# The opening stage of a gated cross-attention and adapter block, its loads and its work put in another order

## Chip, cores and metric

One core of a Trainium2 chip runs the whole kernel. The metric is the device time of one execution in microseconds.

## What is computed

```python
# x: 32 sequences x 64 tokens x 512; ctx has the same shape; 32 query heads, 8 key/value heads, D = 128
def xattn(q_in, ctx, pos, mask, Wq, Wk, Wv, Wo):
    q, k, v = heads(q_in @ Wq), heads(ctx @ Wk), heads(ctx @ Wv)
    q = q * cos[pos] + rotate_half(q) * sin[pos]
    k = k * cos[pos] + rotate_half(k) * sin[pos]
    scores = where(mask == 0, -1e9, q @ k.T / sqrt(D))
    return (softmax(scores) @ v) @ Wo
def ffn(x, A_w, B_w, Wq_w, keys):
    gate = top16_softmax((x @ Wq_w.T) @ keys.T)          # 64 experts of rank 8
    return (x @ A_w.T * repeat(gate, 8)) @ B_w.T * 2
x = x + tanh(g_xattn) * xattn(layernorm(x), ctx, ...)
x = x + tanh(g_ffn) * ffn(layernorm(x), ...)
```

## The kernel before

The 2048 tokens go through in two halves of 1024, each half in two groups of 512 tokens (four tiles of 128). Every large product is made of three (high by high, high by low, low by high parts), so each weight and each activation is split: ScalarE writes the high part, VectorE or GpSimd the low one. One iteration of the attention handles one key/value head with its four query heads in four ticks; a tick is scores, softmax, transposed probabilities and attention for two heads of one group, while the projections of the next tick run between them on TensorE. The opening stage, ahead of the first scores (line 1215), has no such overlap: it loads wkv, the context in four pieces, x, wq and the masks, gathers the rows of the rope table, splits, normalises and turns x tile by tile (line 1042), turns the tables, and makes K0, V0, Q0a and Q0b. Each engine runs its list in program order and waits on semaphores, and the buffers `raw`, `k_rot`, `v_tok`, `q_rot`, `soft` and `prob_t` serve as landing places of the loads, so both the order of the lists and the choice of the places decide when the first scores start. In TensorE's list the opening stage is K0, first tables, V0, the four tiles of the first group, second tables, Q0a, the turn of V0, Q0b and two tiles of the second group.

Of the kernel before, what the change touches and what calls it, by code (L numbers as in the profile page):

```python
# [14 lines left out]
P = 128  # L15
# [26 lines left out]
OPENING = ["K0", "V0", "Q0a", "Q0b"] + SEQ[4:]  # L42
# [32 lines left out]
def flamingo_block(nc, x, ctx_t, mask, pos, gains, wq, wo, wkv, a_t, b_t, router_t, keys_t, rope, ident, out):  # L75
    with ExitStack() as stack:
# [147 lines left out]
        piece_raw = [[raw[:, 1, :], raw[:, 2, :], k_rot_v, v_tok_v]] + [  # L224
            [raw[:, 2, :], raw[:, 2, :], raw[:, 0, :], raw[:, 1, :]]] * 2

        mask_raw = [o.bitcast(I32) for o in (q_rot[:, 0, :], q_rot[:, 1, :], soft_v, prob_t_v)]
# [3 lines left out]
        trig_ps = [[(y_ps[0], y_ps[1]), (soft_ps, proj_ps[2])], [(attn_ps[0], attn_ps[1])] * 2]  # L231
# [38 lines left out]
        def tokens_of(j, t):  # L270
            return resid[:, (j % FFN_GROUPS) * GT + t, :]

# [10 lines left out]
        def _(sp):  # L283
# [61 lines left out]
            sp.dma_start(pos_i[:, :], pos).then_inc(pos_landed, 16)  # L345
            load_piece(0, 0)
            load_piece(0, 1)
            for i in range(2):
                sp.dma_start(resid[:, 2 * i:2 * i + 2, :], x[:, 2 * i:2 * i + 2, :]).then_inc(x_landed[0], 16)
            load_piece(0, 2)  # L350
            load_piece(0, 3)
            sp.wait_ge(piece_lo_ready, 1)
            load_wq(0, 0)
            for i in range(2, 4):
                sp.dma_start(resid[:, 2 * i:2 * i + 2, :], x[:, 2 * i:2 * i + 2, :]).then_inc(x_landed[1], 16)
            sp.wait_ge(piece_lo_ready, 2)
            load_wq(1, 0)
            for part, place_ in enumerate(mask_raw):
                for r in range(2):
                    sp.dma_start(place_[r * S:(r + 1) * S, :], mask[:, part * GROUP:(part + 1) * GROUP]  # L360
                                 ).then_inc(mask_landed[part], 16)
            sp.wait_ge(trig_turned, GROUPS)
            load_wo(0, 0)
            sp.wait_ge(wq_lo_ready[0], 1)
            load_wo(1, 0)
            sp.dma_start(resid[:, TILES:2 * TILES, :], x[:, TILES:2 * TILES, :]).then_inc(x_rest_landed, 16)
            for half in range(HALVES):
                iteration(half * KVH, 1, restart=half == 1)
                with sp.Fori(1, LAST) as g:
                    iteration(half * KVH + g, g + 1)  # L370
                closing_iteration(half * KVH + LAST, half + 1)
# [7 lines left out]
        def _(pool):  # L379
# [41 lines left out]
            def iteration(it, h=None, moments_of=None):  # L421
# [3 lines left out]
                for s in range(TICKS):  # L425
# [15 lines left out]
                    for name in units[1:]:  # L441
                        times_sin(name, owner)
                    if s == 1:
                        wo_part(1, it + 1)
# [22 lines left out]
            gather(0, 0)  # L467
            pool.wait_ge(wkv_lo_ready, 1)
# [3 lines left out]
            inverse_root(0)  # L472
            wq_part(0, 1)
            times_sin("Q0a", 0, opening=True)
            inverse_root(1)
            wq_part(1, 1)
            times_sin("Q0b", 0, opening=True)
            pool.wait_ge(trig_ready, 4)
            for half in range(HALVES):
                if half == 1:  # L480
                    pool.wait_ge(trig_ready, 6)
                iteration(half * KVH, moments_of=half + 1)
# [7 lines left out]
        def _(act):  # L490
# [24 lines left out]
            def turned_hi(j, t):  # L515
# [3 lines left out]
                if j >= 6 and t == 0:  # L519
# [3 lines left out]
                               attn_ps[t % 2][:, :].rearrange("p (c n) -> p c n", c=EC)).then_inc(x_hi_ready, 1)  # L523
# [45 lines left out]
            def iteration(half, it, first=False, closing=False):  # L569
# [3 lines left out]
                for s in range(TICKS):  # L573
# [18 lines left out]
                    if s == 3 and not ending:  # L592
                        wq_part(1, it + 2)
                    if not last:
                        swap(units[1], owner)
                    tables = None
# [54 lines left out]
            piece_part(0, 1)  # L651
            fill_tables(0, 0)
            swap("K0", 0, opening=True)
            piece_part(0, 2)
            piece_part(0, 3)
            lift_values("V0", 0, opening=True)
            turned_hi(0, 0)
            turned_hi(0, 1)
            wq_part(0, 1)
            turned_hi(0, 2)  # L660
            turned_hi(0, 3)
            fill_tables(0, 1)
            swap("Q0a", 0, opening=True)
            wq_part(1, 1)
            swap("Q0b", 0, opening=True)
            turned_hi(1, 0)
            turned_hi(1, 1)
# [28 lines left out]
        def _(dve):  # L696
# [37 lines left out]
            def token_lo(j, t):  # L734
                dve.wait_ge(x_hi_ready, j * GT + t + 1)
                nc.vector.tensor_tensor(x_lo[:, :, x_cols(j, t)],  # L736
                                        attn_ps[t % 2][:, :].rearrange("p (c n) -> p c n", c=EC),
# [113 lines left out]
            def iteration(half, it, first=False, closing=False):  # L851
# [4 lines left out]
                for s in range(TICKS):  # L856
# [32 lines left out]
                    if pair == 0 and not (start and s == 0):  # L889
                        keep_values(it, g)  # L890
                    if not last:
# [17 lines left out]
                    if outputs:  # L909
# [4 lines left out]
                        add_output(done_half, done_it, done_g, 3)  # L914
                    if first and pair == 1:
# [6 lines left out]
                    if last:  # L922
# [10 lines left out]
            dve.wait_ge(wkv_hi_ready, 1)  # L933
            nc.vector.tensor_tensor(flat(wkv_lo), raw[:, 0, :], flat(wkv_hi).bitcast(F32),
                                    ALU.subtract).then_inc(wkv_lo_ready, 1)
            first_piece_lo(0)
            first_piece_lo(1)
            group_stats(0)
            moments(0)
            dve.wait_ge(tanh_ready, 1)  # L940
            nc.vector.tensor_scalar(gate_gain[:, 2:3], gate_gain[:, 1:2], FFN_SCALE, None, ALU.mult).then_inc(gain_ready, 1)
            first_piece_lo(2)
            first_piece_lo(3)
            normalise(0, 0)
            normalise(0, 1)
            dve.wait_ge(trig_ready, 2)
            times_cos("K0", 0, opening=True)
            dve.wait_ge(piece_lo_ready, PIECES)
            add_rotated("K0", 0, opening=True)
# [4 lines left out]
            group_stats(1)  # L954
            token_lo(0, 2)
            token_lo(0, 3)
            moments(1)
# [429 lines left out]
```

## Time and profile before

| | us |
|---|---|
| median of 3 executions | 1244.12 (1243.44 to 1244.47) |
| the profiled execution, its time | 1243.87 |
| the profiled execution, its span in the trace | 1242.0 |
| TensorE busy in the span | 1212.8 (98%) |
| VectorE, ScalarE, GpSimd busy | 755.6, 483.6, 468.5 |
| TensorE busy from 20 to 30, 30 to 40, 40 to 50 us | 5.84, 8.09, 6.01 |
| mean granted clock in the same stretches (share of full) | 0.55, 0.77, 0.58 |
| TensorE waiting in the first 110 us, by releaser | 10.5 low part of the context; 8.0 normalised tiles; 3.4 low part of x; 2.0 rotated queries; 1.2 sine table |

The busy times are of the whole span, and work on several engines overlaps. A wait counts for the time only if nothing else would have held TensorE at that place. From 110 us to 300 us TensorE is busy all the time at the full clock.

### The profile page before, as it was taken

To read this page: it belongs to the slowest core of one execution; us is meant where nothing else is said; L and a number is where in the kernel's file an instruction comes from. 1 tells how busy PE (TensorE), PEld (TensorE's weight loads), DVE (VectorE), ACT (ScalarE), POOL (GpSimd) and SP (SyncE) were. 2 spreads that over 40 slices of the span, in tenths; PEclk is the share of its full clock that TensorE was granted. 3 is DMA by queue.
4 is the path that set the end of the run, shared out by engine and by line. 5 is a ranking of instruction groups with operands and counts; after the bars stand their busy time and mean duration, and the time that the engine had idled before them with its cause. 6 is when DMAs were issued, how large, how long until landed. Compare 5 with 4: busy or idle time off the path is not lost.

```text
span 1242.0 us, 21534 instructions
## 1 busy us (share of the span) xinstructions
PE 1212.8 (98%) x7984; PEld 995.0 (80%) x7984; DVE 755.6 (61%) x1330; ACT 483.6 (39%) x767; POOL 468.5 (38%) x277
## 2 busy tenths in 40 slices
PE   4799999999999999999999999999999999999998
PEld 3588888888888888888888888888888888888887
DVE  6577555556655555676766565555655555776664
ACT  4343434344443434455444434343434334431110
POOL 5253433434342435365353424253533334421000
PEclk8799999999999999999999999999999999999999
DMA  7211110101010101012110101010010101010001
GB/s 261 114 46 41 35 51 34 51 33 51 16 51 17 68 17 66 28 59 91 63 52 18 53 16 68 17 68 17 34 51 34 51 34 51 27 35 17 35 34 51
DMA packets 19354, 60.69 MB, mean 49 GB/s; under 512 B 2544, under 2 KB 2672, under 8 KB 19184
## 3 DMA queue, kind: packets, MB, share of 16 engines
q1 hardware_dynamic: 18080, 57.43, 13.1%
q0 software_dynamic: 768, 2.10, 0.5%
q10 hardware_dynamic: 464, 0.60, 0.2%
q8 instruction: 28, 0.46, 0.1%
q14 instruction: 14, 0.11, 0.0%
HBM read 55.92 MB, written 4.19 MB: 48 GB/s over the span
## 4 chain that ended last, share of the span: by engine, by line
PE 95%; DVE 1%; issue 1%; ACT 0%; POOL 0%; ACTq 0%; DVEq 0%
PE proj_ps L1029 16%; PE proj_ps L1031 15%; PE proj_ps L1030 15%; PE y_ps L1029 11%; PE y_ps L1031 11%; PE y_ps L1030 11%; PE soft_ps L1215 6%; PE attn_ps L1277 6%; PE soft_ps L1254 2%; PE soft_ps L1104 1%; PE attn_ps L1042 1%; PE soft_ps L1164 1%; DVE x_lo L736 0%; PE proj_ps L1142 0%; DVE norm L731 0%
## 5 line engine op out<-in xcount | busy, mean ns | idle before, releaser
L418 POOL TENSOR_TENSOR swapped<-swapped,sin_t 128x512 f32<-128x512 f32 x160 | 235.8, 1474 | 613.9 <-ACT swapped L553 611.9
L1029 PE MATMUL proj_ps<-x_hi,wq_hi 128*128 128x512 f32 x512 | 212.3, 415 | 1.2 <-ACT sin_t L534 1.2
L1029 PE MATMUL y_ps<-wo_hi,o_hi 128*128 128x512 f32 x512 | 202.6, 396 | 0.0
L1031 PE MATMUL proj_ps<-x_hi,wq_lo 128*128 128x512 f32 x512 | 202.2, 395 | 0.0
L1030 PE MATMUL proj_ps<-x_lo,wq_hi 128*128 128x512 f32 x512 | 201.1, 393 | 0.0
L1031 PE MATMUL y_ps<-wo_hi,o_lo 128*128 128x512 f32 x512 | 199.6, 390 | 0.0
L1030 PE MATMUL y_ps<-wo_lo,o_hi 128*128 128x512 f32 x512 | 199.5, 390 | 0.0
L783 DVE SCALAR_TENSOR_TENSOR resid<-y_ps,gate_gain,resid 128x512 f32<-128x512 f32 x128 | 95.7, 748 | 148.3 <-PE y_ps L1031 148.3
L641 ACT CAST o_hi<-attn_ps 128x512 fp32r<-128x512 f32 x128 | 68.7, 588 | 282.0 <-PE attn_ps L1277 282.0
L872 DVE TENSOR_TENSOR soft<-soft_ps,mask_bias 128x512 f32<-128x512 f32 x64 | 44.3, 692 | 165.8 <-PE soft_ps L1215 165.7
L771 DVE TENSOR_TENSOR q_rot<-proj_ps,swapped 128x512 f32<-128x512 f32 x128 | 87.9, 687 | 86.5 <-POOL swapped L418 73.3
L552 ACT COPY swapped<-proj_ps 64x512 f32<-64x512 f32 x160 | 93.3, 583 | 111.5 <-PE proj_ps L1031 111.3
L1029 PEld LDWEIGHTS proj_ps<-x_hi,wq_hi 128*128 128x128 f32 x512 | 97.0, 189 | 23.3 <-ACT sin_t L534 1.6
L1031 PEld LDWEIGHTS proj_ps<-x_hi,wq_lo 128*128 128x128 f32 x512 | 96.9, 189 | 22.6
L1029 PE MATMUL proj_ps<-c_hi,wkv_hi 128*128 128x512 f32 x256 | 103.9, 406 | 10.5 <-DVE c_lo L749 10.5
L755 DVE TENSOR_TENSOR proj_ps<-proj_ps,cos_t 128x512 f32<-128x512 f32 x160 | 110.7, 692 | 4.0 <-ACT swapped L553 1.8
L1031 PEld LDWEIGHTS y_ps<-wo_hi,o_lo 128*128 128x128 f32 x512 | 96.1, 188 | 20.3
L1030 PEld LDWEIGHTS proj_ps<-x_lo,wq_hi 128*128 128x128 f32 x512 | 97.3, 190 | 18.1
L1029 PEld LDWEIGHTS y_ps<-wo_hi,o_hi 128*128 128x128 f32 x512 | 96.2, 188 | 19.2 <-issue 0.4
L1030 PEld LDWEIGHTS y_ps<-wo_lo,o_hi 128*128 128x128 f32 x512 | 96.3, 188 | 19.0
L1031 PE MATMUL proj_ps<-c_hi,wkv_lo 128*128 128x512 f32 x256 | 100.8, 394 | 0.0
L1030 PE MATMUL proj_ps<-c_lo,wkv_hi 128*128 128x512 f32 x256 | 100.5, 392 | 0.0
(127 smaller groups left out, 1877.6 us busy)
## 6 DMA issues: line engine op xcount, KB each, us to landing
raw<-wq_dram SPq DMA_DIRECT2D x32, 512.0 KB, 3.2
raw<-wo_dram SPq DMA_DIRECT2D x32, 512.0 KB, 3.5
raw<-wkv_dram SPq DMA_DIRECT2D x15, 512.0 KB, 3.2
out_dram<-q_rot SPq DMA_DIRECT2D x16, 256.0 KB, 2.0
raw<-ctx_t_dram SPq DMA_DIRECT2D x6, 512.0 KB, 4.4
resid<-x_dram SPq DMA_DIRECT2D x4, 512.0 KB, 9.1
resid<-x_dram SPq DMA_DIRECT2D x1, 2048.0 KB, 9.4
raw<-a_t_dram SPq DMA_DIRECT2D x2, 512.0 KB, 3.5
```

What stands on the lines that cost most here:

```text
L418: nc.gpsimd.tensor_tensor(swapped[:, u % 2, :], swapped[:, u % 2, :], sin_t[:, g * GROUP:(g + 1) * GROUP], ALU.mult).then_inc(sin_done, 1)
L552: nc.scalar.copy(swapped[0:D // 2, u % 2, :], ps[D // 2:D, :])
L641: nc.scalar.copy(o_hi_v[pair][:, b], attn_v[b]).then_inc(o_hi_ready, 1)
L755: nc.vector.tensor_tensor(proj_ps[u % BANKS][:, :], proj_ps[u % BANKS][:, :], cos_t[:, g * GROUP:(g + 1) * GROUP], ALU.mult).then_inc(cos_ ...
L771: nc.vector.tensor_tensor(dst, proj_ps[u % BANKS][:, :], swapped[:, u % 2, :], ALU.add).then_inc(rope_done, 1)
L783: nc.vector.scalar_tensor_tensor(out=r, in0=y_ps[t % 2][:, :], scalar=gate_gain[:, 0:1], in1=r, op0=ALU.mult, op1=ALU.add).then_inc(y_adde ...
L872: nc.vector.tensor_tensor(soft_v, soft_ps[:, :], bias, ALU.add).then_inc(masked_done, 1)
L1029: nc.tensor.matmul(ps, l_hi, r_hi, start=begin and i == 0, stop=False)
L1030: nc.tensor.matmul(ps, l_hi, r_lo, start=False, stop=False)
L1031: done = nc.tensor.matmul(ps, l_lo, r_hi, start=False, stop=end and i == len(parts) - 1)
L1215: done = nc.tensor.matmul(soft_ps[head * S:(head + 1) * S, b * S:(b + 1) * S], q_rot[:, head, b * S:(b + 1) * S], k_rot[:, g * GROUP + b * ...
L1277: done = nc.tensor.matmul(attn_ps[b][:, t * P:(t + 1) * P], v_tok[rows, g * GT + t, :], prob_t[rows, t * P:(t + 1) * P], start=True, stop= ...
```

## The change

The order of TensorE's list in the opening stage becomes: first two tiles, K0 with the other two tiles of the first group between its chunks, first tables, Q0a, Q0b, second tables, V0. The turn of V0 and the first two tiles of the second group move into the first tick, and the last two tiles of the second group are turned in the banks `y_ps`. x is loaded before the context; wq lands in `k_rot` and `v_tok`, the second half of the context lands in `raw` once the first half is split; only two of the four masks are loaded at the start, into `soft` and `prob_t`, and the other two later into `raw`, ahead of wo and the rest of x. The statistics of x come before the context's low parts on VectorE. GpSimd makes the low part of wkv, VectorE those of wq, and GpSimd, in the first tick, those of the context's last two pieces. The statistics of the second group come before K0 is rotated.

```diff
--- before.py
+++ after.py
@@ -39,7 +39,7 @@
 
 
 SEQ = ["Q0a", "Q0b", "K0", "V0", "Q1a", "Q1b", "Q2a", "Q2b", "K1", "V1", "Q3a", "Q3b"]
-OPENING = ["K0", "V0", "Q0a", "Q0b"] + SEQ[4:]
+OPENING = ["K0", "Q0a", "Q0b", "V0"] + SEQ[4:]
 PROJ = len(SEQ)
 ROT = PROJ - GROUPS
 BANKS = 3
@@ -221,14 +221,17 @@
         straight_v = straight[:, :, :].rearrange("p s n -> p (s n)")
 
 
-        piece_raw = [[raw[:, 1, :], raw[:, 2, :], k_rot_v, v_tok_v]] + [
+        piece_raw = [[raw[:, 1, :], raw[:, 2, :], raw[:, 1, :], raw[:, 2, :]]] + [
             [raw[:, 2, :], raw[:, 2, :], raw[:, 0, :], raw[:, 1, :]]] * 2
 
-        mask_raw = [o.bitcast(I32) for o in (q_rot[:, 0, :], q_rot[:, 1, :], soft_v, prob_t_v)]
+        mask_raw = [o.bitcast(I32) for o in (soft_v, prob_t_v, raw[:, 0, 0:GROUP], raw[:, 0, GROUP:2 * GROUP])]
+
+
+        first_wq = [k_rot_v, v_tok_v]
 
 
         trig_place = [[straight_v, raw[:, 0, :]], [raw[:, 2, :], raw[:, 2, :]]]
-        trig_ps = [[(y_ps[0], y_ps[1]), (soft_ps, proj_ps[2])], [(attn_ps[0], attn_ps[1])] * 2]
+        trig_ps = [[(y_ps[0], y_ps[1])] * 2, [(attn_ps[0], attn_ps[1])] * 2]
 
         attn_v = [a[:, :].rearrange("p (t h q) -> p t h q", t=GT, h=2) for a in attn_ps]
         o_hi_v = [o_hi[:, pair, :, :].rearrange("p h (t b q) -> p b t h q", t=GT, b=2) for pair in range(PAIRS)]
@@ -269,6 +272,10 @@
 
         def tokens_of(j, t):
             return resid[:, (j % FFN_GROUPS) * GT + t, :]
+
+        def tile_bank(j, t):
+
+            return (y_ps if j == 1 and t >= 2 else attn_ps)[t % 2]
 
         def x_cols(j, t):
             return slice((j % 2) * GROUP + t * P, (j % 2) * GROUP + (t + 1) * P)
@@ -343,27 +350,39 @@
                     load_piece(h, 2)
 
             sp.dma_start(pos_i[:, :], pos).then_inc(pos_landed, 16)
+            def load_mask(part):
+                for r in range(2):
+                    sp.dma_start(mask_raw[part][r * S:(r + 1) * S, :], mask[:, part * GROUP:(part + 1) * GROUP]
+                                 ).then_inc(mask_landed[part], 16)
+
+            def load_tokens(group):
+                for i in range(2 * group, 2 * group + 2):
+                    sp.dma_start(resid[:, 2 * i:2 * i + 2, :], x[:, 2 * i:2 * i + 2, :]).then_inc(x_landed[group], 16)
+
+            def load_first_wq(pair):
+                sp.dma_start(first_wq[pair], wq[pair * P:(pair + 1) * P, :]).then_inc(wq_landed[pair], 16)
+
+            load_tokens(0)
             load_piece(0, 0)
             load_piece(0, 1)
-            for i in range(2):
-                sp.dma_start(resid[:, 2 * i:2 * i + 2, :], x[:, 2 * i:2 * i + 2, :]).then_inc(x_landed[0], 16)
+            load_first_wq(0)
+            load_mask(0)
+            load_tokens(1)
+            load_first_wq(1)
+            load_mask(1)
+            sp.wait_ge(piece_lo_ready, 1)
             load_piece(0, 2)
+            sp.wait_ge(piece_lo_ready, 2)
             load_piece(0, 3)
-            sp.wait_ge(piece_lo_ready, 1)
-            load_wq(0, 0)
-            for i in range(2, 4):
-                sp.dma_start(resid[:, 2 * i:2 * i + 2, :], x[:, 2 * i:2 * i + 2, :]).then_inc(x_landed[1], 16)
-            sp.wait_ge(piece_lo_ready, 2)
-            load_wq(1, 0)
-            for part, place_ in enumerate(mask_raw):
-                for r in range(2):
-                    sp.dma_start(place_[r * S:(r + 1) * S, :], mask[:, part * GROUP:(part + 1) * GROUP]
-                                 ).then_inc(mask_landed[part], 16)
             sp.wait_ge(trig_turned, GROUPS)
+            for part in range(GROUPS, HALVES * GROUPS):
+                load_mask(part)
+            sp.wait_ge(bias_ready, HALVES * GROUPS)
             load_wo(0, 0)
-            sp.wait_ge(wq_lo_ready[0], 1)
+            sp.wait_ge(piece_lo_ready, 3)
             load_wo(1, 0)
             sp.dma_start(resid[:, TILES:2 * TILES, :], x[:, TILES:2 * TILES, :]).then_inc(x_rest_landed, 16)
+            sp.wait_ge(piece_lo_ready, PIECES)
             for half in range(HALVES):
                 iteration(half * KVH, 1, restart=half == 1)
                 with sp.Fori(1, LAST) as g:
@@ -418,7 +437,7 @@
                 nc.gpsimd.tensor_tensor(swapped[:, u % 2, :], swapped[:, u % 2, :],
                                         sin_t[:, g * GROUP:(g + 1) * GROUP], ALU.mult).then_inc(sin_done, 1)
 
-            def iteration(it, h=None, moments_of=None):
+            def iteration(it, h=None, moments_of=None, start=False):
 
 
                 ending = h == HALVES
@@ -440,6 +459,9 @@
                         wq_part(1, it + 2)
                     for name in units[1:]:
                         times_sin(name, owner)
+                    if start and s == 0:
+                        piece_part(0, 2)
+                        piece_part(0, 3)
                     if s == 1:
                         wo_part(1, it + 1)
                     if s == 2 and not ending:
@@ -465,21 +487,20 @@
             pool.wait_ge(half_ready, 1)
             pool.wait_ge(pos_step, POS_STEPS)
             gather(0, 0)
+            wkv_part(1)
+            inverse_root(0)
             pool.wait_ge(wkv_lo_ready, 1)
             gather(0, 1)
             pool.wait_ge(trig_ready, 2)
             times_sin("K0", 0, opening=True)
-            inverse_root(0)
-            wq_part(0, 1)
+            inverse_root(1)
             times_sin("Q0a", 0, opening=True)
-            inverse_root(1)
-            wq_part(1, 1)
             times_sin("Q0b", 0, opening=True)
             pool.wait_ge(trig_ready, 4)
             for half in range(HALVES):
                 if half == 1:
                     pool.wait_ge(trig_ready, 6)
-                iteration(half * KVH, moments_of=half + 1)
+                iteration(half * KVH, moments_of=half + 1, start=half == 0)
                 with pool.Fori(1, LAST) as g:
                     iteration(half * KVH + g)
                 iteration(half * KVH + LAST, h=half + 1)
@@ -520,7 +541,7 @@
                     act.wait_ge(z_done, (j - 5) * GT)
                 act.wait_ge(x_turned, j * GT + t + 1)
                 nc.scalar.copy(x_hi[:, :, x_cols(j, t)],
-                               attn_ps[t % 2][:, :].rearrange("p (c n) -> p c n", c=EC)).then_inc(x_hi_ready, 1)
+                               tile_bank(j, t)[:, :].rearrange("p (c n) -> p c n", c=EC)).then_inc(x_hi_ready, 1)
 
             def fill_tables(half, g):
                 if half == 1:
@@ -591,8 +612,14 @@
                         router_part()
                     if s == 3 and not ending:
                         wq_part(1, it + 2)
+                    if first and half == 0 and s == 0:
+                        turned_hi(1, 0)
+                        turned_hi(1, 1)
                     if not last:
                         swap(units[1], owner)
+                    if first and half == 0 and s == 0:
+                        piece_part(0, 2)
+                        piece_part(0, 3)
                     tables = None
                     if closing and s == 2 and not ending:
                         tables = 0
@@ -649,22 +676,18 @@
             wkv_part(1)
             piece_part(0, 0)
             piece_part(0, 1)
+            turned_hi(0, 0)
+            turned_hi(0, 1)
+            weights_hi(flat3(wq_hi[:, 0]), first_wq[0], wq_landed[0], wq_hi_ready[0], 1)
+            turned_hi(0, 2)
+            turned_hi(0, 3)
             fill_tables(0, 0)
             swap("K0", 0, opening=True)
-            piece_part(0, 2)
-            piece_part(0, 3)
+            weights_hi(flat3(wq_hi[:, 1]), first_wq[1], wq_landed[1], wq_hi_ready[1], 1)
+            swap("Q0a", 0, opening=True)
+            swap("Q0b", 0, opening=True)
+            fill_tables(0, 1)
             lift_values("V0", 0, opening=True)
-            turned_hi(0, 0)
-            turned_hi(0, 1)
-            wq_part(0, 1)
-            turned_hi(0, 2)
-            turned_hi(0, 3)
-            fill_tables(0, 1)
-            swap("Q0a", 0, opening=True)
-            wq_part(1, 1)
-            swap("Q0b", 0, opening=True)
-            turned_hi(1, 0)
-            turned_hi(1, 1)
             for half in range(HALVES):
                 iteration(half, half * KVH, first=True)
                 with act.Fori(1, LAST) as g:
@@ -734,7 +757,7 @@
             def token_lo(j, t):
                 dve.wait_ge(x_hi_ready, j * GT + t + 1)
                 nc.vector.tensor_tensor(x_lo[:, :, x_cols(j, t)],
-                                        attn_ps[t % 2][:, :].rearrange("p (c n) -> p c n", c=EC),
+                                        tile_bank(j, t)[:, :].rearrange("p (c n) -> p c n", c=EC),
                                         x_hi[:, :, x_cols(j, t)].bitcast(F32),
                                         ALU.subtract).then_inc(x_lo_ready, 1)
 
@@ -886,8 +909,13 @@
                     dve.wait_ge(inv_done, tick0 + (s + 1))
                     nc.vector.tensor_tensor(soft[:, :, :], soft[:, :, :], per_row(row_inv[:, :], S),
                                             ALU.mult).then_inc(probs_done, 1)
-                    if pair == 0 and not (start and s == 0):
+                    if pair == 0:
                         keep_values(it, g)
+                    if start and s == 0:
+                        normalise(1, 2)
+                        normalise(1, 3)
+                        token_lo(1, 0)
+                        token_lo(1, 1)
                     if not last:
                         times_cos(units[0], owner)
                     if outputs:
@@ -912,6 +940,10 @@
                             token_lo(turning[0], turning[1])
                             token_lo(turning[0], turning[1] + 1)
                         add_output(done_half, done_it, done_g, 3)
+                    if start and s == 0:
+                        for part in range(GROUPS, HALVES * GROUPS):
+                            make_bias(part)
+                        dve.wait_ge(bias_ready, HALVES * GROUPS)
                     if first and pair == 1:
                         group_stats(2 * (half + 1) + g)
                         moments(2 * (half + 1) + g)
@@ -930,45 +962,41 @@
             nc.vector.tensor_tensor(pos_f[:, :], pos_f[:, :], pos_w[:, :], ALU.add).then_inc(pos_step, 1)
             dve.wait_ge(pos_step, 3)
             nc.vector.tensor_scalar(pos_u[:, :], pos_f[:, :], 0.0, float(MAX_POS - 1), ALU.max, ALU.min).then_inc(pos_step, 1)
-            dve.wait_ge(wkv_hi_ready, 1)
-            nc.vector.tensor_tensor(flat(wkv_lo), raw[:, 0, :], flat(wkv_hi).bitcast(F32),
-                                    ALU.subtract).then_inc(wkv_lo_ready, 1)
-            first_piece_lo(0)
-            first_piece_lo(1)
             group_stats(0)
             moments(0)
+            first_piece_lo(0)
+            normalise(0, 0)
+            normalise(0, 1)
+            first_piece_lo(1)
             dve.wait_ge(tanh_ready, 1)
             nc.vector.tensor_scalar(gate_gain[:, 2:3], gate_gain[:, 1:2], FFN_SCALE, None, ALU.mult).then_inc(gain_ready, 1)
-            first_piece_lo(2)
-            first_piece_lo(3)
-            normalise(0, 0)
-            normalise(0, 1)
-            dve.wait_ge(trig_ready, 2)
-            times_cos("K0", 0, opening=True)
-            dve.wait_ge(piece_lo_ready, PIECES)
-            add_rotated("K0", 0, opening=True)
             token_lo(0, 0)
             normalise(0, 2)
             token_lo(0, 1)
             normalise(0, 3)
-            group_stats(1)
+            dve.wait_ge(wq_hi_ready[0], 1)
+            nc.vector.tensor_tensor(flat3(wq_lo[:, 0]), first_wq[0], flat3(wq_hi[:, 0]).bitcast(F32),
+                                    ALU.subtract).then_inc(wq_lo_ready[0], 1)
             token_lo(0, 2)
             token_lo(0, 3)
+            group_stats(1)
             moments(1)
-            for part in range(HALVES * GROUPS):
-                make_bias(part)
-            dve.wait_ge(bias_ready, HALVES * GROUPS)
+            dve.wait_ge(trig_ready, 2)
+            times_cos("K0", 0, opening=True)
+            dve.wait_ge(wq_lo_ready[0], 1)
+            add_rotated("K0", 0, opening=True)
+            make_bias(0)
+            times_cos("Q0a", 0, opening=True)
+            add_rotated("Q0a", 0, opening=True)
+            dve.wait_ge(wq_hi_ready[1], 1)
+            nc.vector.tensor_tensor(flat3(wq_lo[:, 1]), first_wq[1], flat3(wq_hi[:, 1]).bitcast(F32),
+                                    ALU.subtract).then_inc(wq_lo_ready[1], 1)
+            times_cos("Q0b", 0, opening=True)
+            add_rotated("Q0b", 0, opening=True)
             normalise(1, 0)
             normalise(1, 1)
-            times_cos("Q0a", 0, opening=True)
-            keep_values(0, 0)
-            add_rotated("Q0a", 0, opening=True)
-            times_cos("Q0b", 0, opening=True)
-            add_rotated("Q0b", 0, opening=True)
-            token_lo(1, 0)
-            token_lo(1, 1)
-            normalise(1, 2)
-            normalise(1, 3)
+            make_bias(1)
+            dve.wait_ge(bias_ready, GROUPS)
             dve.wait_ge(trig_ready, 4)
             for half in range(HALVES):
                 if half == 1:
@@ -1036,10 +1064,13 @@
                 pe.wait_ge(normed, j * GT + t + 1)
                 if tick is not None:
                     pe.wait_ge(o_lo_ready, tick * 2)
-                if j * GT + t >= 2:
+                if j == 1 and t >= 2:
+
+                    pe.wait_ge(trig_ready, 2 * GROUPS)
+                elif j * GT + t >= 2:
                     pe.wait_ge(x_lo_ready, j * GT + t - 1)
                 for c in range(EC):
-                    last = nc.tensor.transpose(attn_ps[t % 2][:, c * P:(c + 1) * P],
+                    last = nc.tensor.transpose(tile_bank(j, t)[:, c * P:(c + 1) * P],
                                                norm[:, t % 2, c * P:(c + 1) * P], eye[:, :])
                 last.then_inc(x_turned, 1)
 
@@ -1064,7 +1095,7 @@
                 else:
                     pe.wait_ge(rope_done, (it - back) * ROT + r + 1)
 
-            def project_context(name, it, half, fresh=False, opening=False):
+            def project_context(name, it, half, fresh=False, opening=False, aside={}):
                 u, _, g = place(name, opening)
                 pe.wait_ge(wkv_hi_ready, it + 1)
                 pe.wait_ge(wkv_lo_ready, it + 1)
@@ -1078,6 +1109,8 @@
                     done = three_products(proj_ps[u % BANKS][:, :], [
                         (wkv_hi[:, kv, c, :], wkv_lo[:, kv, c, :], c_hi[:, c, cols], c_lo[:, c, cols])],
                         begin=c == 0, end=c == EC - 1)
+                    if c in aside:
+                        turn_tile(0, aside[c], None)
                 done.then_inc(proj_done, 1)
 
             def project_query(name, it, half, fresh=False, opening=False):
@@ -1095,11 +1128,10 @@
                     (wq_hi[:, pair, c, d], wq_lo[:, pair, c, d], x_hi[:, c, cols], x_lo[:, c, cols])
                     for c in range(EC)]).then_inc(proj_done, 1)
 
-            def turn_values(it, g, opening=False):
-                u, _, _ = place(f"V{g}", opening)
+            def turn_values(it, g):
+                u, _, _ = place(f"V{g}")
                 pe.wait_ge(v_lifted, it * GROUPS + g + 1)
-                if not opening:
-                    pe.wait_ge(masked_done, it * TICKS + (g * PAIRS + 1))
+                pe.wait_ge(masked_done, it * TICKS + (g * PAIRS + 1))
                 for t in range(GT):
                     last = nc.tensor.transpose(soft_ps[:, t * D:(t + 1) * D],
                                                swapped[:, u % 2, t * P:(t + 1) * P], eye[:, :])
@@ -1113,7 +1145,10 @@
                     pe.wait_ge(wo_lo_ready[pair], it + 1)
                 pe.wait_ge(o_hi_ready, (m * PAIRS + pairs[-1] + 1) * 2)
                 pe.wait_ge(o_lo_ready, (m * PAIRS + pairs[-1] + 1) * 2)
-                if pairs[0] == 0 and not (opening and t < 2):
+                if opening and t < 2:
+
+                    pe.wait_ge(x_lo_ready, 2 * GT)
+                elif pairs[0] == 0:
 
                     pe.wait_ge(y_added, m * GT + t - 1)
                 tok = slice(t * P, (t + 1) * P)
@@ -1206,9 +1241,7 @@
                         turning = (2 * half + 1, 2)
 
                     pe.wait_ge(rope_done, it * ROT + rotated)
-                    if start and s == 0:
-                        pe.wait_ge(v_copied, 1)
-                    else:
+                    if not (start and s == 0):
                         pe.wait_ge(probs_copied, n)
                     for b in range(GB):
                         for head in range(2):
@@ -1221,7 +1254,10 @@
                         route_group(0)
                     else:
                         make(units[0], s)
-                    if pair == 0 and not (start and s == 0):
+                    if start and s == 0:
+                        turn_tile(1, 0, None)
+                        turn_tile(1, 1, None)
+                    if pair == 0:
                         turn_values(it, g)
                     if last:
                         bottleneck(0)
@@ -1270,7 +1306,7 @@
                     if not (start and s == 0):
                         pe.wait_ge(o_lo_ready, n * 2)
                     if turning:
-                        pe.wait_ge(x_lo_ready, turning[0] * GT + turning[1] + 2)
+                        pe.wait_ge(x_lo_ready, turning[0] * GT + turning[1] + (0 if start else 2))
                     for t in range(GT):
                         for b, seen in enumerate([even_done, attn_done]):
                             rows = slice(b * S, (b + 1) * S)
@@ -1280,18 +1316,15 @@
                                 done.then_inc(seen, 1)
 
             pe.wait_ge(small_landed, 32)
-            project_context("K0", 0, 0, fresh=True, opening=True)
+            turn_tile(0, 0, None)
+            turn_tile(0, 1, None)
+            project_context("K0", 0, 0, fresh=True, opening=True, aside={0: 2, 1: 3})
             turn_trig(0, 0)
+            project_query("Q0a", 0, 0, fresh=True, opening=True)
+            project_query("Q0b", 0, 0, opening=True)
+            pe.wait_ge(trig_ready, 2)
+            turn_trig(0, 1)
             project_context("V0", 0, 0, opening=True)
-            for t in range(GT):
-                turn_tile(0, t, None)
-            turn_trig(0, 1)
-            pe.wait_ge(trig_ready, 4)
-            project_query("Q0a", 0, 0, fresh=True, opening=True)
-            turn_values(0, 0, opening=True)
-            project_query("Q0b", 0, 0, opening=True)
-            turn_tile(1, 0, None)
-            turn_tile(1, 1, None)
             for half in range(HALVES):
                 iteration(half, half * KVH, first=True)
                 with pe.Fori(1, LAST) as g:
```

## Rows read from the trace of the kernel before

**Rows 1.** Timeline of the first 70 us, GpSimd: start, duration, line, tile.

```profile
8.25 1.81 POOL L406 DMA_INDIRECT straight<-rope_dram,pos_u  x1 [0.30 <-issue]
...
19.80 2.02 POOL L412 TENSOR_TENSOR rstd<-var_eps,minus_half 128x4 f32<-128x4 f32 x1
...
26.18 2.58 POOL L382 TENSOR_TENSOR wq_lo<-raw,wq_hi 128x1024 fp32r<-128x1024 f32 x1 [4.36 <-ACT wq_hi L493]
```

**Rows 2.** The chain that ended last, from 0 to 75 us: one product each.

```profile
49.77 0.43 PE proj_ps L1029
...
52.13 0.23 PE proj_ps L1029
```

**Rows 3.** Timeline from 35 to 72 us: first and second scores, attention between them.

```profile
46.22 1.97 PE L1215 MATMUL soft_ps<-k_rot,q_rot 128*64 128x64 f32 x32 [2.01 <-DVE q_rot L771]
...
60.20 1.16 PE L1277 MATMUL attn_ps<-prob_t,v_tok 64*128 64x128 f32 x16 [3.36 <-DVE x_lo L736]
61.30 1.15 PE L1215 MATMUL soft_ps<-k_rot,q_rot 128*64 128x64 f32 x32
```

## Prediction

> The change acts on the opening stage alone, where TensorE waits for other engines; from the second tick on TensorE is full, and a start earlier by some time there is the end earlier by the same time. So I ask when the second scores start, 61.30 us before [rows 3].
>
> TensorE now starts later than before, since its first work is a tile. GpSimd ends the first gather at 10.06, then splits wkv for 2.58 and takes the root for 2.02, so the rstd is there at about 14.7 [rows 1]. The first tiles follow at about 15.5. K0 is then paced by VectorE, which splits and normalises between its chunks, until about 24, and the first tables end near 25.7. Q0a, Q0b and V0 are 36 products. At 0.23 us each they are 8.3 us, and the first few will still take 0.43 [rows 2]. With the second tables they end near 36. Q0b's rotation ends at about the same time, so the first scores start near 36.4 instead of 46.22: 9.8 us gained, mostly the idle time and the low clock between K0 and the rotated queries.
>
> The first tick took 15.08 us before, with a wait of 3.36 in it [rows 3]. It gains the higher clock of Q1a, about 2 us, but takes in two tiles, the turn of V0, and two casts of the context on ScalarE ahead of the copy of the probabilities, so that TensorE waits again, about 3.5 us. I put it at 14.4. The second scores then start near 50.8, 10.5 us earlier, and the time is about 1233.6.
>
> The strongest way to the other side: the late masks hold back wo and the rest of x, and GpSimd's two splits hold back the second tick's rotations, so that each wait lets the clock fall and the first two ticks give back over 12 us, which would end at about 1246.
>
> I predict 1233.8 us, range 1230.0 to 1238.5; faster 0.92, same 0.05, slower 0.03.

## The result and the profile after

| | before | after |
|---|---|---|
| median | 1244.03 us (1243.44 to 1244.47) | 1230.57 us (1230.12 to 1232.62) |
| executions | 4 | 4 |
| span in the trace | 1242.0 us | 1229.0 us |

The ratio is 0.989, 95% interval 0.9872 to 0.9908: 13.5 us less. Both kernels run 7984 products on TensorE.

TensorE's waits in the first 110 us of the kernel after, by releaser (total, times, longest):

```profile
PE attn_ps L1073 <- DVE norm L754: 15.2, 1, 15.2
PE attn_ps L1313 <- ACT prob_t L653: 3.4, 1, 3.4
PE soft_ps L1248 <- DVE q_rot L794: 0.9, 1, 0.9
```

The same view of the kernel before:

```profile
PE proj_ps L1029 <- DVE c_lo L749: 10.5, 1, 10.5
PE attn_ps L1042 <- DVE norm L731: 8.0, 4, 3.7
PE attn_ps L1277 <- DVE x_lo L736: 3.4, 1, 3.4
PE soft_ps L1215 <- DVE q_rot L771: 2.0, 1, 2.0
PE proj_ps L1029 <- ACT sin_t L534: 1.2, 1, 1.2
```

The first line of each is the wait for the first work: TensorE starts 4.6 us later now. Between there and the first scores it waited 8.0 + 1.2 + 2.0 = 11.2 us before, and waits 0.9 us after.

Engines by stretch, kernel before (busy us and instructions of PE, PEld, DVE, ACT, POOL, then the granted clock, DMA share, GB/s):

```profile
22.00:26.00 4.00, 2.42 (x10) 2.03 (x11) 3.91 (x8) 2.01 (x3) 0.00 (x0) 0.50 0.83 208
26.00:30.00 4.00, 3.42 (x16) 2.68 (x14) 4.00 (x8) 1.82 (x5) 2.58 (x1) 0.50 0.00 0
30.00:34.00 4.00, 3.42 (x8) 2.75 (x9) 2.15 (x12) 0.53 (x2) 0.00 (x0) 0.50 0.95 336
...
58.00:62.00 4.00, 1.80 (x40) 1.71 (x42) 1.89 (x3) 0.91 (x3) 0.08 (x1) 1.00 0.00 0
```

and after:

```profile
22.00:26.00 4.00, 4.00 (x22) 3.41 (x21) 3.71 (x12) 3.15 (x5) 0.78 (x1) 1.00 0.70 252
26.00:30.00 4.00, 4.00 (x23) 3.41 (x22) 2.73 (x5) 3.01 (x7) 3.29 (x4) 1.00 0.00 0
30.00:34.00 4.00, 3.13 (x42) 2.39 (x41) 3.27 (x6) 1.11 (x3) 1.88 (x1) 1.00 0.53 135
46.00:50.00 4.00, 4.00 (x51) 3.56 (x48) 3.86 (x4) 1.07 (x2) 2.10 (x1) 0.59 0.06 16
```

From 22 to 34 us the granted clock was 0.50, the 1.2 GHz level, before; it is 1.00, 2.4 GHz, after. From 46 to 50 us the kernel after is low itself, behind its one wait of 3.4 us.

The start of the kernel after, from its timeline (start, duration, engine, line, operation), with the places that answer to [rows 1] and [rows 3]:

```profile
7.95 2.47 DVE L729 BATCH_NORM_STATS2 stats<-resid 128x6 f32<-128x512 f32 x4 [4.62 <-DMA resid<-x_dram]
...
9.29 2.35 POOL L401 TENSOR_TENSOR wkv_lo<-raw,wkv_hi 128x1024 fp32r<-128x1024 f32 x1
...
10.45 1.23 DVE L737 TENSOR_TENSOR mean<-stats 128x4 f32<-128x4 f32 x1
...
12.45 1.97 POOL L431 TENSOR_TENSOR rstd<-var_eps,minus_half 128x4 f32<-128x4 f32 x1 [0.81 <-DVE var_eps L746]
...
15.15 1.94 PE L1073 MATMUL attn_ps<-eye,norm 128*128 128x128 f32 x8 [15.15 <-DVE norm L754]
...
32.72 1.15 PE L1248 MATMUL soft_ps<-k_rot,q_rot 128*64 128x64 f32 x32 [0.87 <-DVE q_rot L794]
...
45.64 1.16 PE L1313 MATMUL attn_ps<-prob_t,v_tok 64*128 64x128 f32 x16 [3.42 <-ACT prob_t L653]
45.85 2.87 DVE L766 TENSOR_SCALAR mask_bias<-raw 128x512 bf16<-128x512 int32 x2
46.73 1.97 PE L1248 MATMUL soft_ps<-k_rot,q_rot 128*64 128x64 f32 x32
...
64.73 1.15 PE L1248 MATMUL soft_ps<-k_rot,q_rot 128*64 128x64 f32 x32
```

The first scores come 46.22 − 32.72 = 13.5 us earlier, the second 61.30 − 46.73 = 14.6 us, and the span ends 13.0 us earlier. The difference, about 1.5 us, goes at the second scores and right behind them: they take 1.97 us instead of the 1.15 us before, and the first products behind them run at the low clock. The third scores, at 64.73 us instead of 77.79, are already only 13.1 us earlier, like the end.

### The profile page after: what moved, and what is told of

Read it like the earlier page. It is cut to its first block, busy times and chain, and to the rows that moved or that the text cites. A ratio compares the mean times of both kernels' runs of the same rounds, so it can differ in the third digit from the quotient of the medians.

```text
span 1229.0 us, 21538 instructions
## 1 busy us (share of the span) xinstructions
PE 1205.4 (98%) x7984; PEld 991.3 (81%) x7984; DVE 753.9 (61%) x1329; ACT 483.7 (39%) x767; POOL 471.3 (38%) x278
## 3 DMA queue, kind: packets, MB, share of 16 engines
q1 hardware_dynamic: 18080, 57.43, 13.5%
## 4 chain that ended last, share of the span: by engine, by line
PE 97%; DVE 1%; ACT 1%; DMA 1%; POOL 0%; issue 0%; SPq 0%; DVEq 0%; ACTq 0%
PE proj_ps L1057 17%; PE proj_ps L1059 16%; PE proj_ps L1058 16%; PE y_ps L1057 11%; PE y_ps L1059 11%; PE y_ps L1058 11%; PE soft_ps L1248 6%; PE attn_ps L1313 6%; PE soft_ps L1290 2%; PE soft_ps L1136 1%; PE attn_ps L1073 1%; PE soft_ps L1199 1%; DMA resid<-x_dram 1%; PE proj_ps L1177 0%; ACT x_hi L543 0%
```

## Experiments

The "before" of each comparison is the kernel before, timed in the same job.

### x loaded behind the context again

```diff
-            load_tokens(0)
             load_piece(0, 0)
             load_piece(0, 1)
+            load_tokens(0)
```

> The kernel after the change, with the first two context pieces loaded ahead of the first group's x again. Theory A (the gain is the sum of several queues made shorter, each worth a few us, and the load order is one): the statistics wait for x until about 12.5 us instead of 7.95, the root and the first tiles follow, and everything behind moves together: TensorE starts near 18.7 instead of 15.15, first scores near 36.3 instead of 32.72, time about 3.6 us longer, near 1234.2. Rival B (the load order is what the gain comes from): 8 us or more longer, above 1238.5. Rival C (VectorE's queue between K0's chunks set the pace, and x's arrival is hidden by it): under 1 us longer.

Measured: 1234.16 us (1233.57 to 1234.40), ratio to before 0.9924 (0.9908 to 0.9941). In its trace the first tile and the first scores are

```profile
18.40 1.94 PE L1073 MATMUL attn_ps<-eye,norm 128*128 128x128 f32 x8 [18.40 <-DVE norm L754]
...
35.39 1.15 PE L1248 MATMUL soft_ps<-k_rot,q_rot 128*64 128x64 f32 x32 [0.88 <-DVE q_rot L794]
```

The first tile stands 3.3 us later than after the change, the first scores 2.7 us and the second, at 50.19 us, 3.5 us. The gain over before shrinks from 13.5 to 9.7 us: by the medians the load order is worth 3.6 to 3.8 us, as theory A said. The profiled executions show 2.8 us of it (spans of 1231.8 and 1229.0 us).

### The second group's block back in the opening

```diff
@@ GpSimd
+            times_sin("Q0a", 0, opening=True)
             inverse_root(1)
-            times_sin("Q0a", 0, opening=True)
@@ VectorE, in the opening
-            group_stats(1)
-            moments(1)
             dve.wait_ge(trig_ready, 2)
...
             add_rotated("K0", 0, opening=True)
+            group_stats(1)
+            moments(1)
             make_bias(0)
+            make_bias(1)
+            normalise(1, 0)
+            normalise(1, 1)
             times_cos("Q0a", 0, opening=True)
...
             add_rotated("Q0b", 0, opening=True)
-            normalise(1, 0)
-            normalise(1, 1)
-            make_bias(1)
+            token_lo(1, 0)
+            token_lo(1, 1)
+            normalise(1, 2)
+            normalise(1, 3)
@@ TensorE (ScalarE alike), moved here out of the first tick
             project_context("V0", 0, 0, opening=True)
+            turn_tile(1, 0, None)
+            turn_tile(1, 1, None)
```

> The kernel after the change, with the second group's block back where it was: its statistics behind K0's rotation, its root behind Q0a's sine, its first two normalised tiles ahead of Q0a's rotation, its four tiles' work in the opening. Theory A: Q0a's rotation waits for statistics, root and tiles; first scores near 36.6 instead of 32.72, with TensorE idle for about 3 us before them; the first tick is lighter by two tiles; time 3 to 6 us longer, 1233.5 to 1236.5, the upper end if the clock falls in that wait. Rival D (the second group's block is nearly all of the gain): 9 us or more longer. Rival E (it hides behind V0 on TensorE): under 1 us.

Measured: 1237.29 us (1236.64 to 1237.80), ratio to before 0.9949 (0.9932 to 0.9965); the gain over before is 6.6 us of 13.5. VectorE and TensorE ahead of the first scores:

```profile
32.75 1.95 DVE L753 TENSOR_SCALAR norm<-resid,mean,rstd 128x512 f32<-128x512 f32 x2 [0.61 <-POOL rstd L431]
34.30 1.11 PE L1071 MATMUL attn_ps<-eye,norm 128*128 128x128 f32 x8 [1.58 <-DVE norm L753]
34.62 0.69 DVE L777 TENSOR_TENSOR proj_ps<-proj_ps,cos_t 128x512 f32<-128x512 f32 x1
...
38.55 1.97 PE L1246 MATMUL soft_ps<-k_rot,q_rot 128*64 128x64 f32 x32 [3.14 <-DVE q_rot L793]
```

Q0a's rotation stands behind the two normalised tiles, the first scores start at 38.55 instead of 32.72, and they run at the low clock (1.97 us). This part is worth 6.9 us by that difference (6.7 against the median of the change itself). The time is a little over the upper end of the expectation, and the first scores came 2 us later than the 36.6 expected.

### The kernel before, with that block alone moved into the first tick

```diff
-            normalise(1, 0)
-            normalise(1, 1)
             times_cos("Q0a", 0, opening=True)
...
             add_rotated("Q0b", 0, opening=True)
+            normalise(1, 0)
+            normalise(1, 1)
@@ and the first two tiles of the second group, on every engine, in the first tick
```

> The kernel before, with one part alone: the second group's first normalised tiles behind the rotations of Q0a and Q0b, and the turning of its first two tiles in the first tick. Theory A: Q0b's sine product still stands behind GpSimd's low part of wq, so the first scores come near 43.4 instead of 46.22, and the time falls by 3 to 4 us, to near 1240.5. Rival D (this block is nearly all of the gain): first scores before 38, time under 1235.

Measured: 1242.57 us (1241.66 to 1243.45), ratio 0.9985 (0.9975 to 0.9994), 1.3 us less. GpSimd's list and the first scores:

```profile
39.14 2.33 POOL L382 TENSOR_TENSOR wq_lo<-raw,wq_hi 128x1024 fp32r<-128x1024 f32 x1
41.44 1.25 POOL L418 TENSOR_TENSOR swapped<-swapped,sin_t 128x512 f32<-128x512 f32 x1
...
43.53 1.97 PE L1217 MATMUL soft_ps<-k_rot,q_rot 128*64 128x64 f32 x32 [4.74 <-DVE q_rot L772]
...
58.24 1.56 PE L1282 MATMUL attn_ps<-prob_t,v_tok 64*128 64x128 f32 x16 [3.36 <-DVE x_lo L737]
59.73 1.97 PE L1217 MATMUL soft_ps<-k_rot,q_rot 128*64 128x64 f32 x32
```

The first scores start at 43.53, as expected: Q0b's sine product stands behind the split of wq in GpSimd's list. TensorE waits 4.7 us there. Of the 2.7 us won at the first scores 1.6 are left at the second (59.73 instead of 61.30), as the first tick now holds the two tiles. In this trace the clock also fell behind the same wait of 3.36 us that the kernel before passes at the full clock: the second scores take 1.97 us instead of 1.15, and the span is only 0.4 us shorter. The profiled execution is the slowest of the ten (1243.45 us). The time fell by less than the 3 to 4 us expected. So the block is worth 6.9 us where everything else of the change is in place and 1.3 us where nothing is. Both rivals that gave one part the whole gain fall.

### The casts of the late context behind the copy of the probabilities

```diff
                     if not last:
                         swap(units[1], owner)
-                    if first and half == 0 and s == 0:
-                        piece_part(0, 2)
-                        piece_part(0, 3)
...
                     nc.scalar.copy(prob_t[:, :], soft_ps[:, :]).then_inc(probs_copied, 1)
+                    if first and half == 0 and s == 0:
+                        piece_part(0, 2)
+                        piece_part(0, 3)
```

> The kernel after the change, with ScalarE's two casts of the late context pieces behind the copy of the first tick's probabilities instead of ahead of it. If these casts hold that copy, the wait of 3.42 us ahead of the first attention product falls to 1.3 to 1.8 us, the granted clock stays up, the second scores take 1.15 us instead of 1.97, and the time falls by about 3 us, to near 1227.5. The rival, that the softmax chain or the x casts set the copy: the wait stays over 3 us and the time within 0.5 us of the kernel after the change.

Measured: 1231.11 us (1229.81 to 1232.33), ratio to before 0.9902 (0.9886 to 0.9919): no difference from the change as it is, where about 3 us less was expected. The shorter wait and the full clock came, the time did not. TensorE, VectorE and GpSimd:

```profile
43.35 1.16 PE L1313 MATMUL attn_ps<-prob_t,v_tok 64*128 64x128 f32 x16 [1.54 <-ACT prob_t L650]
...
44.31 4.92 POOL L401 TENSOR_TENSOR c_lo<-raw,c_hi 128x1024 fp32r<-128x1024 f32 x2 [1.26 <-ACT c_hi L534]
44.44 1.15 PE L1248 MATMUL soft_ps<-k_rot,q_rot 128*64 128x64 f32 x32
...
44.97 4.55 DVE L766 TENSOR_SCALAR mask_bias<-raw 128x512 bf16<-128x512 int32 x2
...
49.56 0.69 DVE L895 TENSOR_TENSOR soft<-soft_ps,mask_bias 128x512 f32<-128x512 f32 x1
```

The wait fell from 3.42 to 1.54 us, the second scores take 1.15 us and start 2.3 us earlier. But VectorE's two mask biases now lie beside GpSimd's two splits and take 4.55 us, where two such biases took 0.76 us in the kernel before. The second softmax starts at 49.56, and TensorE waits for it and for a rotation behind it:

```profile
PE soft_ps L1290 <- DVE soft L910: 1.5, 1, 1.5
...
PE proj_ps L1057 <- DVE q_rot L794: 0.8, 1, 0.8
```

The third scores then start 1.0 us earlier than after the change:

```profile
63.68 1.15 PE L1248 MATMUL soft_ps<-k_rot,q_rot 128*64 128x64 f32 x32
```

So of the 2.3 us and the 1.5 us of low clock, 3.8 together, this trace keeps 1.0 us (its span is 1228.0 us against 1229.0), and the medians show none of it.

### The late context in the opening again

```diff
@@ ScalarE
             swap("K0", 0, opening=True)
+            piece_part(0, 2)
+            piece_part(0, 3)
@@ VectorE
             add_rotated("K0", 0, opening=True)
+            first_piece_lo(2)
+            first_piece_lo(3)
@@ both parts taken out of the first tick
```

> The kernel after the change, with the casts of the late context pieces on ScalarE behind K0's copies, and their low parts on VectorE behind K0's rotation, in the opening instead of the first tick. If deferring them is part of the gain: first scores 2 us or more later and the time 1.5 to 3 us longer. If deferring them only moved the cost: first scores near 33.9 instead of 32.72, then the first tick without the wait of 3.42 us in full (1.5 left), without the low clock and without VectorE's mask biases beside GpSimd's splits, and the time 1 to 2.5 us shorter than the kernel after the change, 1228 to 1229.5.

Measured: 1233.29 us at the median, 1229.93 to 1233.67 over four executions, ratio to before 0.9911 (0.9887 to 0.9935). The profiled execution is the fastest of the four (1229.93 us, span 1228.1). In it the first scores start at 35.14, 2.4 us later than after the change:

```profile
35.14 1.15 PE L1246 MATMUL soft_ps<-k_rot,q_rot 128*64 128x64 f32 x32 [2.95 <-DVE q_rot L790]
...
47.29 1.15 PE L1246 MATMUL soft_ps<-k_rot,q_rot 128*64 128x64 f32 x32
47.80 0.76 DVE L762 TENSOR_SCALAR mask_bias<-raw 128x512 bf16<-128x512 int32 x2
```

and the second only 0.6 us later, at the full clock, with biases of 0.76 us. Deferring the context moves 2.4 us out of the opening and costs nearly the same in the first tick. The time can't tell more: its interval overlaps that of the change, the profiled execution agrees with "it only moved the cost", and the other three, 1233.06 to 1233.67 us, agree with "it is part of the gain" and have no trace. Neither expectation is settled.

### Products that keep TensorE at work through two waits of the kernel before

```diff
             project_context("V0", 0, 0, opening=True)
+            for _ in range(15):
+                nc.tensor.matmul(attn_ps[0][:, :], wkv_hi[:, 0, 0, :], c_hi[:, 0, 0:GROUP], start=True, stop=True)
             for t in range(GT):
                 turn_tile(0, t, None)
...
             project_query("Q0b", 0, 0, opening=True)
+            pe.wait_ge(x_lo_ready, 3)
+            for _ in range(12):
+                nc.tensor.matmul(attn_ps[0][:, :], wkv_hi[:, 0, 0, :], c_hi[:, 0, 0:GROUP], start=True, stop=True)
             turn_tile(1, 0, None)
```

> The kernel before, with 15 idle products between V0 and the first tile and 12 between Q0b and the second group's first tile. They write a bank that nobody reads at that time and change no result; they only keep TensorE at work through its waits of 3.7 and 3.0 us. If the low clock (0.43 us instead of 0.23 us a product) cost time by itself, Q0a (1.9 us), the first scores (0.8 us) and Q1a (1.9 us) get shorter, and the time falls by 3.5 to 5 us, to near 1239.5. The rival, that other engines set every one of these starts and the low clock hid behind them: the time falls by less than 1.5 us, or rises where the idle products run past the waits.

Measured: 1247.63 us (1243.77 to 1249.71), ratio 1.0024 (1.0010 to 1.0038), 3.5 us longer. The fillers took the long waits away but not the shorter ones:

```profile
23.06 1.11 PE L1042 MATMUL attn_ps<-eye,norm 128*128 128x128 f32 x8 [0.35 <-DVE norm L731]
25.96 0.66 PE L1042 MATMUL attn_ps<-eye,norm 128*128 128x128 f32 x4 [1.79 <-DVE norm L731]
28.53 0.92 PE L1042 MATMUL attn_ps<-eye,norm 128*128 128x128 f32 x4 [1.92 <-DVE norm L731]
```

and the clock, full at first, was at 0.50 again from 30 to 34 us, and at 0.61 from 62 to 66:

```profile
26.00:30.00 4.00, 2.08 (x12) 1.84 (x13) 4.00 (x5) 1.10 (x2) 2.19 (x1) 0.85 0.00 0
30.00:34.00 4.00, 2.84 (x10) 2.15 (x9) 3.93 (x15) 1.15 (x3) 0.00 (x0) 0.50 0.46 168
...
62.00:66.00 4.00, 4.00 (x48) 3.40 (x45) 1.66 (x3) 1.07 (x2) 0.00 (x0) 0.61 0.02 4
```

So the first products of Q0a ran low as before, and the run says nothing on what the clock alone would give back. One tile's normalisation also fell beside GpSimd's split of wq and took 2.06 us instead of 0.54. The second scores start 1.2 us later than before, at 62.53, and the third 2.8 us later, at 80.56: here too the clock fell behind the wait of 3.36 us ahead of the second scores, and about 1.5 of the 2.9 us by which the span grew come from there.

## Why the prediction was right in kind and too small in size

The kernel was forecast at 1233.8 us and took 1230.57.

**The main cause.** The kernel became 13.5 us faster because the opening stage no longer queues work that the first scores don't need ahead of work that they do. TensorE's waits between its first product and the first scores fell from 11.2 to 0.9 us, and from about 19 us up to the first scores its clock was at the full level. The time of TensorE up to the first scores adds up: it starts at 15.15 instead of 10.52 us (−4.6), waits 10.3 us less, and has two tiles and the turn of V0 less to do ahead of the first scores (1.3 us at the full clock: in the chain of the kernel after, the two tiles take 0.87 us and the turn 0.44). That leaves 13.5 + 4.6 − 10.3 − 1.3 = 6.5 us less for the same products. About 5 us of it is the clock, which was granted at 0.50 from 22 to 34 us before and at 1.00 after. This is an estimate from the starts of the products: at the low level the wide ones start every 0.43 us instead of 0.23 and those of 128 columns every 0.21 instead of 0.11, and up to the first scores some 18 wide and 32 narrow ones ran low before, some 4 and 12 after. The other 1.5 us were not taken apart; some of it lies around the waits, where the last product runs out (0.39 us from start to end, 0.23 from start to start). That the low clock is an effect of the waits is read off the traces. A run that filled the two long waits of the old kernel with idle products still fell to 0.50 at 30 us behind waits of 1.8 and 1.9 us, and took 3.5 us more, so how much the clock would be worth with the waits left in is open.

**Which parts.** With the second group's statistics, root and first tiles put back ahead of the first queries' rotation, the changed kernel took 1237.29 us and kept 6.6 us of the gain: that block is the largest part, 6.9 us. With x loaded behind the context again it took 1234.16 us and kept 9.7: 3.8 us. If the two add up, 2.8 us remain for the other moves together (the queries ahead of V0, the splits of wq on VectorE, the late masks and context); they were not run together. None is the whole cause. The block moved alone in the old kernel gave 1.3 us, since Q0b's sine product still stood behind GpSimd's split of wq until 41.44 us and the first scores started at 43.53 instead of 46.22, with two tiles more in the tick behind them.

**The later start of TensorE** was forecast for 15.5 us, from the gather, the split of wkv and the root one behind another in GpSimd's list; it was 15.15. The number was right, the path only in part. The split ended at 11.64 us, and the root began at 12.45, after 0.81 us of waiting for the variance of x. That path starts at 7.95 us, where x had landed and VectorE began its statistics; with x loaded behind the context they began at 12.27 and the first tile stood 3.3 us later. The split held this path too, by another way than the list: VectorE's mean, 0.17 us with x loaded late, took 1.23 us beside it and ended at 11.68. That both paths end within a microsecond of each other is luck.

**K0 and the first tables** were forecast to end near 24 and 25.7 us, K0 paced by VectorE's work between its chunks. This is the step that was mis-sized. K0's last product started at 21.48 and Q0a's first at 22.51 us, 3.2 us ahead of the forecast: TensorE hardly waited between the chunks, and the clock was full from about 19 us on. Q0a, Q0b, the second tables and V0 were forecast at 10.3 us with their first products at the low clock, and took 9.4 us with none there. The wait ahead of the first scores was 0.9 us, forecast at 0.4. So the first scores, forecast for 36.4 us, started at 32.72: 13.5 us gained there instead of 9.8.

The Trainium skill, TensorE: Matmul & The Clock Gate, section "What's actually happening", says that the throttled state is the default and that activity releases it. By that rule the low clock of the old opening is its waits' doing, and the traces agree for the opening: products ran low behind its waits of 3.7 and 3.0 us, and none ran low from 20 to 46 us in the kernel after. Which wait brings the clock down they do not settle: see the last point below.

**The first tick** was forecast at 14.4 us with a wait of about 3.5; it took 46.73 − 32.72 = 14.0 us with a wait of 3.42. That was right. ScalarE's two casts of the context held the copy of the probabilities: with the casts behind that copy the wait was 1.54 us.

**"Earlier there is earlier at the end by the same"** missed a term. The second scores came 14.6 us earlier and the span ended 13.0 us earlier. Behind the wait of 3.42 us the clock fell, so the second scores took 1.97 us instead of 1.15 and the first products behind them were low: 1.5 us given back. The wait was in the sum, what follows it was not. The second scores came 4.1 us ahead of the 50.8 forecast, and this loss took 1.5 of them back: two misses of opposite sign, which left the time 3.2 us under the forecast. Later on nothing differs: from 75 us to the end TensorE waits 0.8 us in either trace.

**The other side**, late masks and GpSimd's context splits that hold the second tick, did not come. wo was issued at 48.75 us and nobody waited for it. But its seed was there: VectorE's two mask biases took 2.87 us beside the splits, and with the casts moved behind the copy they took 4.55 us and held the second softmax to 49.56 us. TensorE waited 2.3 us for it and for a rotation behind it, and most of what the shorter wait had gained was gone: 1.0 us was left in the trace and none in the medians, 1231.11 us against 1230.57. With the late context split in the opening again, the second scores came at 47.29 instead of 46.73 us and the time (1233.29 us, 1229.93 to 1233.67) can't be told from that of the change.

## What to carry to other kernels

In an opening stage, read every engine's list up to the first product of the steady part and ask of each entry whether that product needs it; what it doesn't need goes behind it, on all engines at once, since one part moved alone (1.3 us of 13.5) stops at the next queue. Price a wait of the matrix engine with the low clock that may follow it: here a wait of 3.4 us cost 1.5 us more in some traces and nothing more in another. When a wait is removed, look at what the work then lies beside: here a wait of 3.4 us became one of 1.5, and the next tick waited 2.3 us more, where VectorE's and GpSimd's operations met.

## What the hardware showed that was not expected

- VectorE's normalisations and mask biases (TENSOR_SCALAR, one input in SBUF) stand still beside GpSimd's splits. Two normalisations took 3.91 us beside them in the kernel before, against 0.99 us alone; two mask biases 4.55 us against 0.76. Not every operation does: the statistics of the second group, also of one input in SBUF, took 2.47 us in the kernel before with a split of 2.58 us beside them, and 2.46 us alone in the kernel after. It goes the other way too: GpSimd's sine product took 2.37 us where VectorE's split of wq (two inputs in SBUF, 1.22 us) started with it, against 1.29 us. From the timelines of before and after:

```profile
39.02 2.33 POOL L382 TENSOR_TENSOR wq_lo<-raw,wq_hi 128x1024 fp32r<-128x1024 f32 x1
39.13 3.91 DVE L731 TENSOR_SCALAR norm<-resid,mean,rstd 128x512 f32<-128x512 f32 x2 [6.91 <-issue]
```

```profile
29.51 2.37 POOL L437 TENSOR_TENSOR swapped<-swapped,sin_t 128x512 f32<-128x512 f32 x1 [0.71 <-ACT swapped L574]
29.51 1.22 DVE L992 TENSOR_TENSOR wq_lo<-v_tok,wq_hi 128x1024 fp32r<-128x1024 f32 x1
```

  The Trainium skill, SBUF — State Buffer, section "Who interferes with whom", says that VectorE and GpSimd share a pair of ports, that some VectorE instructions (`tensor_scalar` among them) can take it for the whole instruction, and that the one that issues second is then blocked. The traces agree: the biases of 4.55 us end at 49.52, when GpSimd's splits have ended at 49.23.
- A wait of nearly the same length does not always bring the clock down. It fell behind 3.42 us in the kernel after (0.59 from 46 to 50 us), and stayed at 1.00 behind 3.36 us in the kernel before (58 to 62 us) and behind 2.95 us with the late context split in the opening. The same wait of 3.36 us in two variants of the old kernel was followed by the low level: scores of 1.97 us with the second group's block moved, and a granted clock of 0.61 (62 to 66 us) with idle products ahead. So a difference of about 1.5 us between two such kernels can be this alone.
